# A third state buffer and a new order of scan and products on VectorE, in a kernel that overlaps a state-space layer, attention and experts

**Trace summary.** One profiled execution on the slowest core, in us unless ns is written; L12 is line 12 of the kernel. 1 busy time (PEld: TensorE's weight loads), 2 busy tenths in 40 slices (PEclk: granted clock), 3 DMA queues, 4 the chain that ended last, 5 costly groups with the idle time before them and its releaser, 6 DMA issues. The chain is left out here.

```text
span 1948.3 us, 21291 instructions
## 1 busy us (share of the span) xinstructions
PE 1553.8 (80%) x7346; PEld 991.0 (51%) x7346; DVE 1550.3 (80%) x2279; ACT 1298.7 (67%) x2331; POOL 350.4 (18%) x420
## 2 busy tenths in 40 slices
PE   5455346874688899879987899888988888999998
PEld 2111022542255565656565665555554655677776
DVE  2599899969998988899898989898898999623220
ACT  2534433873387768786787768776778775677776
POOL 0000100221012122121122112222122221222212
PEclk9566558995798999989998999899998998999999
DMA  3055844695468667776588667876687776733334
GB/s 89 5 120 106 167 99 95 120 193 108 86 124 168 130 127 151 151 151 129 117 159 158 125 125 154 161 140 117 138 156 136 152 149 130 133 66 74 67 69 84
DMA packets 86698, 240.06 MB, mean 123 GB/s; under 512 B 7565, under 2 KB 34240, under 8 KB 67520
## 3 DMA queue, kind: packets, MB, share of 16 engines
q0 software_dynamic: 58320, 223.37, 60.4%
q1 hardware_dynamic: 28272, 15.34, 2.7%
HBM read 11.14 MB, written 4.19 MB: 8 GB/s over the span
## 5 line engine op out<-in xcount | busy, mean ns | idle before, releaser
L854 DVE TENSOR_TENSOR_SCAN hs<-dA,hs 128x1024 f32<-128x1024 f32 x256 | 572.5, 2278 | 4.3 <-ACT dA L540 1.2
L1196 PE MATMUL ffn_bank<-fnT,w1s 128*128 128x512 f32 x928 | 495.1, 653 | 74.2 <-ACT wout_tmp L576 42.3
L1208 PEld LDWEIGHTS ffn_bank<-w2s,hid 128*128 128x128 f32 x3328 | 422.1, 199 | 30.6 <-issue 22.0
L1208 PE MATMUL ffn_bank<-w2s,hid 128*128 128x128 f32 x3328 | 421.8, 282 | 0.0
L1156 PE MATMUL bc_bank<-bcs,sel 96*128 96x512 bf16 x512 | 224.8, 446 | 230.3 <-DVE hs L865 188.4
L844 DVE TENSOR_TENSOR hs<-du,bc_bank 128x1024 f32<-128x1024 f32 x256 | 301.6, 1214 | 73.7 <-DMA ypost<-hs 42.4
L584 ACT ACTIVATE hid<-ffn_bank 128x512 f32<-128x512 f32 x464 | 266.0, 598 | 139.7 <-PE ffn_bank L1196 138.4
L438 POOL DMA_DIRECT2D xres<-wout_tmp x256 | 241.3, 1001 | 611.8 <-ACT wout_tmp L576 572.2
L1196 PEld LDWEIGHTS ffn_bank<-fnT,w1s 128*128 128x128 f32 x928 | 183.1, 206 | 288.4 <-issue 146.0
L865 DVE TENSOR_TENSOR hs<-hs,bc_bank 128x1024 f32<-128x1024 f32 x256 | 301.9, 1218 | 21.2 <-PE bc_bank L1156 17.4
L576 ACT ACTIVATE wout_tmp<-ffn_bank,wt 128x128 f32<-128x128 f32 x832 | 235.1, 382 | 89.5 <-PE ffn_bank L1208 87.0
(11 more groups left out here) (155 smaller groups left out, 1351.4 us busy)
## 6 DMA issues: line engine op xcount, KB each, us to landing
ypost<-hs POOLq DMA_DIRECT2D x128, 1024.0 KB, 7.3
xres<-wout_tmp POOLq DMA_DIRECT2D x256, 256.0 KB, 5.6
delta<-du POOLq DMA_DIRECT2D x14, 1024.0 KB, 7.3
delta<-soft POOLq DMA_DIRECT2D x7, 1024.0 KB, 12.7
piX<-in_x SPq DMA_DIRECT2D x8, 512.0 KB, 6.1
xres<-in_x SPq DMA_DIRECT2D x8, 512.0 KB, 6.1
out<-xres SPq DMA_DIRECT2D x8, 512.0 KB, 3.2
w1s<-in_w SPq DMA_DIRECT2D x1, 1024.0 KB, 6.5
```

The source lines that it names most:

```text
L854: last = nc.vector.tensor_tensor_scan(h[:, dh, :], dA[(n + q) % 3][:, dh, :], h[:, dh, :], 0.0, ALU.mult, ALU.add)
L1196: nc.tensor.matmul(ffn_bank[bank][:, :], w1s[:, e, fc * P:(fc + 1) * P], fnT[f][:, th * BANK:(th + 1) * BANK], start=True, stop=True).then ...
L1208: last = nc.tensor.matmul(ffn_bank[bank][:, tb * C:(tb + 1) * C], hid[:, v, fc, tb * P:(tb + 1) * P], w2s[:, e, fc, :], start=(fc == 0), s ...
```

**Old kernel.**

| | before |
|---|---|
| time, median of 3 runs | 1950.69 us |
| profiled execution: its time / its span | 1950.03 us / 1948.3 us |
| PE busy | 1553.8 us (80%) |
| VectorE (DVE) busy | 1550.3 us (80%) |
| ScalarE (ACT) busy | 1298.7 us (67%) |
| granted TensorE clock, share of full speed | 0.88 |

**Task.**

```python
delta = softplus(xp[..., :1] * dt_w[:, 0] + dt_b)
Bm, Cm = xp[..., 1:1 + d_state], xp[..., 1 + d_state:]
dA = exp(delta[..., None] * A)                        # A = -exp(A_log), 16 states
dBx = delta[..., None] * Bm[:, :, None, :] * xs[..., None]
h = dA_t * h + dBx_t                                  # over t, a scan
y_t = einsum('bdn,bn->bd', h, C_t)
y = (ys + xs * D) * silu(z);  out = y @ out_w.T + residual
...
x = x + ssm(layernorm(x))
x = x + experts(layernorm(x))
x = x + attention(layernorm(x))
x = x + experts(layernorm(x))
```

**Modification.** There are three state buffers and one du. VectorE multiplies the first state's du with B ahead of the loop; then, for state n, it scans, multiplies state n+1's du with B, and multiplies state n with C, across the border of two rows too. The order in which TensorE spreads B and C follows; a unit runs 3 spreads ahead in the new order, 1 before. The softplus's temporary is now the tile that the attention uses for its weights and squares (`aux`), so its logarithm moves to the end of slot A1, behind the attention's output projection, and the order of the three additions to delta changes. Some DVE steps of the chains in between stand elsewhere relative to scan and products.

```diff
-        du = [sb(f"du{i}", [P, DH, T]) for i in range(2)]
+        du = sb("du", [P, DH, T])
...
-        hs = [sb(f"hs{i}", [P, DH, T]) for i in range(2)]
+        hs = [sb(f"hs{i}", [P, DH, T]) for i in range(3)]
...
-        wch = sb("wch", [P, T])
-        wsq = sb("wsq", [P, T])
+        aux = sb("aux", [P, 2, T])
+        wch, wsq = aux[:, 0, :], aux[:, 1, :]
...
+        def b_use(j, th):
+            return th if j == 0 else 2 * TH * j - TH + th
+        def c_use(j, th):
+            return 2 * TH * j + (2 * TH if j < NS * NB - 1 else TH) + th
...
             def add_delta(b, q, part):
-                if part == 0:
-                    pool.wait_ge(soft_ready, b + 1)
-                else:
+                if part > 0:
                     pool.wait_ge(delta_added, 16 * (3 * (b - 1) + part))
-                if part == 2:
-                    pool.wait_ge(rest_signed, b)
-                src = soft if part == 1 else du[q]
+                pool.wait_ge((m_act, soft_ready, rest_signed)[part], b if part == 2 else b + 1)
+                src = soft if part == 0 else aux
                 nc.gpsimd.dma_start(delta[q][:, :, :], src[:, :, :], accum_op=ALU.add).then_inc(delta_added, 16)
...
             def sum_states(b, q, n):
-                pool.wait_ge(bc_free, 1 + BC_USES * b + 2 * TH * (n + 1))
+                pool.wait_ge(bc_free, 1 + c_use(j, TH - 1) + 1)
-                nc.gpsimd.dma_start(ypost[q][:, :, :], hs[n % 2][:, :, :], accum_op=ALU.add).then_inc(hc_added, 16)
+                nc.gpsimd.dma_start(ypost[q][:, :, :], hs[j % 3][:, :, :], accum_op=ALU.add).then_inc(hc_added, 16)
...
+            def prep_log(b, i):
                 act.wait_ge(m_act, b + 1)
-                nc.scalar.activation(du[q][:, :, :], soft[:, :, :], ACT.Ln, bias=1.0).then_inc(soft_ready, 1)
+                if has(i, 2):
+                    act.wait_ge(side_full, side_use(i, S_AOUT[TH - 1]) + 1)
+                nc.scalar.activation(aux[:, :, :], soft[:, :, :], ACT.Ln, bias=1.0).then_inc(soft_ready, 1)
...
                     if experts:
                         weigh_expert(i, f, g, 3)
+                    if slot == "A1" and p:
+                        prep_log(i + 1, i)
...
             def prep_one(b, q):
-                    dve.wait_ge(delta_added, 16 * (3 * (b - 1) + 1))
+                    dve.wait_ge(delta_added, 16 * (3 * (b - 1) + 2))
...
             def times_b(b, q, n):
-                if j >= 2:
-                    dve.wait_ge(hc_added, (j - 1) * 16)
+                if j >= 3:
+                    dve.wait_ge(hc_added, (j - 2) * 16)
...
                 for s, slot in enumerate(SLOTS):
-                    state(times_b, n0)
+                    state(scan, n0)
                     if mslot == "A2" and m:
                         norm(a_step, xm, i, LN_FFN2)
...
                     if mslot == "A3" and m:
                         route_top(a_step, i, 1)
-                    state(scan, n0)
+                    state(times_b, n0 + 1)
...
                     state(times_c, n0)
...
                     if mslot == "A1" and m:
                         weigh(a_step, i)
-                    state(times_b, n1)
+                    state(scan, n1)
                     if mslot == "A0" and m:
                         head_weights(a_step, i)
                     if slot == "B1" and h:
                         norm(h_step, xh, i, LN_FFN1)
-                    state(scan, n1)
+                    if slot == "A0" and p:
+                        prep_low(i + 1, q1, 1)
+                    if slot == "A3" and p:
+                        prep_du(i + 1, q1)
+                    state(times_b, n1 + 1)
                     if slot == "B0" and p:
                         prep_norm(m_step, i + 1, q1)
...
-                pe.wait_ge(bc_free, 1 + BC_USES * b + max(u - 2, 0))
+                pe.wait_ge(bc_free, 1 + max(u - 2, 0))
...
-            AHEAD = 1
+            AHEAD = 3
```

More of the change, by code:

```diff
@@ L233, in hybrid_kernel @@
         N_LOADS = 16
-        BC_USES = 2 * TH * NS
+        SPREADS = 2 * TH * NS * NB
         P_CONV = TH
@@ L409, in add_delta @@
             def add_delta(b, q, part):
-                if part == 0:
-                    pool.wait_ge(soft_ready, b + 1)
-                else:
+                if part > 0:
                     pool.wait_ge(delta_added, 16 * (3 * (b - 1) + part))
-                if part == 2:
-                    pool.wait_ge(rest_signed, b)
-                src = soft if part == 1 else du[q]
+                pool.wait_ge((m_act, soft_ready, rest_signed)[part], b if part == 2 else b + 1)
+                src = soft if part == 0 else aux
                 nc.gpsimd.dma_start(delta[q][:, :, :], src[:, :, :], accum_op=ALU.add).then_inc(delta_added, 16)
             def sum_states(b, q, n):
+                j = NS * b + n
                 if n == 0:
                     pool.wait_ge(yinit, b + 1)
-                pool.wait_ge(bc_free, 1 + BC_USES * b + 2 * TH * (n + 1))
-                if NS * b + n > 0:
-                    pool.wait_ge(hc_added, 16 * (NS * b + n))
-                nc.gpsimd.dma_start(ypost[q][:, :, :], hs[n % 2][:, :, :], accum_op=ALU.add).then_inc(hc_added, 16)
+                pool.wait_ge(bc_free, 1 + c_use(j, TH - 1) + 1)
+                if j > 0:
+                    pool.wait_ge(hc_added, 16 * j)
+                nc.gpsimd.dma_start(ypost[q][:, :, :], hs[j % 3][:, :, :], accum_op=ALU.add).then_inc(hc_added, 16)
             def add_expert(i, f, g, v):
@@ L513, in prep_soft @@
                 nc.scalar.activation(soft[:, :, :], soft[:, :, :], ACT.Exp, scale=-1.0).then_inc(m_act, 1)
+            def prep_log(b, i):
                 act.wait_ge(m_act, b + 1)
-                nc.scalar.activation(du[q][:, :, :], soft[:, :, :], ACT.Ln, bias=1.0).then_inc(soft_ready, 1)
+                if has(i, 2):
+                    act.wait_ge(side_full, side_use(i, S_AOUT[TH - 1]) + 1)
+                nc.scalar.activation(aux[:, :, :], soft[:, :, :], ACT.Ln, bias=1.0).then_inc(soft_ready, 1)
             def sign_rest(b, q):
                 act.wait_ge(soft_one, b + 1)
-                nc.scalar.activation(du[q][:, :, :], du[q][:, :, :], ACT.Copy, scale=-1.0).then_inc(rest_signed, 1)
+                nc.scalar.activation(aux[:, :, :], aux[:, :, :], ACT.Copy, scale=-1.0).then_inc(rest_signed, 1)
             def prep_end(b, q):
@@ L535, in decay @@
                 j = NS * b + n
[L537 to L540, removed]
+                if j >= 3:
+                    act.wait_ge(scanned, j - 2)
+                nc.scalar.activation(dA[j % 3][:, :, :], delta[q][:, :, :], ACT.Exp,
                                      scale=Aneg[:, n:n + 1]).then_inc(dA_ready, 1)
@@ L629, in _ @@
             prep_soft(0, 0)
+            prep_log(0, 0)
             silu_set()
@@ L823, in prep_one @@
                 else:
-                    dve.wait_ge(delta_added, 16 * (3 * (b - 1) + 1))
-                nc.vector.tensor_scalar(du[q][:, :, :], soft[:, :, :], 1.0, -1.0, ALU.add, ALU.add).then_inc(soft_one, 1)
+                    dve.wait_ge(delta_added, 16 * (3 * (b - 1) + 2))
+                nc.vector.tensor_scalar(aux[:, :, :], soft[:, :, :], 1.0, -1.0, ALU.add, ALU.add).then_inc(soft_one, 1)
             def prep_du(b, q):
@@ L831, in prep_du @@
                     dve.wait_ge(delta_added, 48 * b)
-                nc.vector.tensor_tensor(du[q][:, :, :], delta[q][:, :, :], ypost[q][:, :, :], ALU.mult).then_inc(du_ready, 1)
+                nc.vector.tensor_tensor(du[:, :, :], delta[q][:, :, :], ypost[q][:, :, :], ALU.mult).then_inc(du_ready, 1)
                 dve.wait_ge(du_ready, b + 1)
@@ L836, in times_b @@
                 j = NS * b + n
-                if j >= 2:
-                    dve.wait_ge(hc_added, (j - 1) * 16)
+                if j >= 3:
+                    dve.wait_ge(hc_added, (j - 2) * 16)
                 for th in range(TH):
                     cols = slice(th * BANK, (th + 1) * BANK)
-                    u = 2 * TH * n + th
-                    dve.wait_ge(bc_full, BC_USES * b + u + 1)
-                    nc.vector.tensor_tensor(hs[n % 2][:, :, cols], du[q][:, :, cols],
+                    u = b_use(j, th)
+                    dve.wait_ge(bc_full, u + 1)
+                    nc.vector.tensor_tensor(hs[j % 3][:, :, cols], du[:, :, cols],
                                             bc_bank[u % 3][:, :].unsqueeze(1).to_broadcast([P, DH, BANK]),
@@ L849, in scan @@
                 j = NS * b + n
-                h = hs[n % 2]
-                dve.wait_ge(bc_free, 1 + BC_USES * b + 2 * TH * n + TH)
+                h = hs[j % 3]
+                dve.wait_ge(bc_free, 1 + b_use(j, TH - 1) + 1)
                 dve.wait_ge(dA_ready, j + 1)
                 for dh in range(DH):
-                    last = nc.vector.tensor_tensor_scan(h[:, dh, :], dA[(n + q) % 3][:, dh, :], h[:, dh, :], 0.0,
```

(40 more changed lines are left out.)

**Forecast.** VectorE was taken to bound the loop over rows, so its idle time there counts. 1950.7 - 42 (state buffer waits) + 20 (late attention steps) = 1928.7, so 1929 us, range 1902 to 1957 us.

**Outcome.** Slower: a run takes 7.3% more time than it did.

| | after |
|---|---|
| time, median of 4 runs | 2090.22 us (2088.83 to 2093.38) |
| ratio to the kernel before, from all runs of both and not from the two medians | 1.0734, 95% interval 1.0716 to 1.0752 |
| profiled execution: its time / its span | 2089.24 us / 2087.4 us |
| PE / DVE / ACT busy | 1585.5 / 1538.8 / 1296.6 us |
| granted TensorE clock, share of full speed | 0.859 |

What follows compares the result with a forecast made beforehand.

Steps and rivals of the forecast that it cites:

- the wait for state buffers goes, worth 42 us: VectorE's product with B waits for its state buffer until a sum lands in ypost; nearly all 42 us should go.
- the waits for spreads stay, as there are still three banks and four products in a row: VectorE's waits for TensorE's spreads, 13.3 us in 400 us, stay, with four products in a row between scans.
- the steps reaching VectorE a scan late cost 20 us in all: Attention's turn, logits and projection come about a scan later; waits grow to 2 to 5 us in each of six rows.
- the moved logarithm fits where ScalarE waits anyway: On ScalarE, the softplus's moved logarithm falls into time when ScalarE waits anyway; no cost in the sum.
- The strongest way to the other side, 1991 us: Three attention steps each cost VectorE a whole 4.56 us scan in six rows, 82 us; slower had chance 0.14.

**Why the prediction was wrong.**

The kernel was to be faster, 1929 us, and took 2090.22. The main cause of the 7.3% is VectorE's new order of scan, next product with B and product with C, with the chains' steps at new places in between. With the same three state buffers, one du and shared tile, and the logarithm added first, the old order took 1925.24 us and the new one 2022.82 us when a unit of TensorE ran one spread ahead in both: 98 us for the order. With two spreads ahead the new order took 2003.99 us, and with three, as in the change, 2037.59: 112 us. The second cause is the order of the three additions to delta, 53 us with three spreads ahead: with the logarithm added second the kernel took 2090.22 us, with it added first 2037.59. So the 139.5 us between the two medians are 25.5 won by the buffers together with the softplus part, 112.4 lost by the new order, and 52.6 lost by the additions.

Point by point:

- *That the wait for state buffers goes, worth 42 us.* It went: 42.4 us before, none after. But it was not worth its length. With three state buffers, one du and the moved softplus in the old order, the kernel took 1925.24 us, a ratio of 0.9882 to the kernel before, and its span was 24.1 us shorter; 18.5 of the 42.4 us came back as waits for spreads, because a product that no longer waits for its buffer waits for its PSUM bank.
- *That the waits for spreads stay, as there are still three banks and four products in a row.* Near enough in the sum, 48.5 us before and 57.5 after, but they changed places: the product with C waited 52.0 us for spreads in place of 17.4, and the product with B 5.5 in place of 31.1. The 13.3 us in 400 us that the prediction named were those of the product with B alone; the one with C had 6.3 more in that stretch. With one spread ahead in the new order the two waited 192.9 us together.
- *That the steps reaching VectorE a scan late cost 20 us in all.* This step failed, and 112 us stand in its place. The mechanism was seen: some units of TensorE now wait for a product that stands behind the scan. It was priced for three attention steps, and for these the size was about right: VectorE's wait for the attention's logits grew by 23.5 us (13.6 before, 37.1 after), that for its turned weights by 7.2 (7.6 and 14.8), and that for its projection fell by 2.4 (14.4 and 12.0). But TensorE takes its work in program order, so that everything else in those units came late too, above all the z product and so dA (51.8 us of the scan's waiting, 1.2 before) and the high part of B and C (77.1, 39.0 before). With one spread ahead in place of three, the waits for dA, for that high part and for the logits fell to 0.3, 29.9 and 13.6 us, which shows that TensorE's lateness had made them.
- *That the moved logarithm fits where ScalarE waits anyway.* This term, put at nothing, failed as well, and 53 us stand in its place. The logarithm did not hold ScalarE's dA back: moved alone, in the old order, it left the scan's wait for dA at 0.4 us. The cost was on another engine. The logarithm became the second of three chained additions, and VectorE may rewrite the tile only when that one has landed; in one row the addition was issued at 862.30 us and took 12.68 us, and VectorE stood 6.98 us. Over seven rows that is 50.8 us, 0.5 before.
- *The strongest way to the other side, 1991 us.* It took the same gate, with a whole scan of delay for each of three attention steps, 82 us. The attention's own waits did not grow so much; the steps that it left out, and the second addition, brought the kernel to 2090.

A wait does not always cost its length. The softplus part alone, put into the old order, made a wait of 47.2 us and cost 23 us of time, since the state buffers' wait fell by 20.2 us meanwhile.

Why no lead (the number of spreads that a unit runs ahead) suits the new order is shown in part. With three spreads ahead, TensorE waits 307.8 us for the product with B behind the scan, and what ScalarE and VectorE need of it is late. With one, TensorE reaches some of the chains' steps before VectorE has done them, and stands there with the next spreads behind it: it waited 38.8 us for the residual sum (13.6 before) and 20.1 us for the normalized tile (4.6 before). With two, these two waits are 10.4 and 4.6 us, the products still wait 120.6 us for spreads, and what holds the spreads back there stays open. In each of the runs in the new order, moreover, TensorE waited 70 to 79 us for ScalarE to take the experts' hidden sums out of PSUM, 46.3 in the old order with the same buffers and 31.8 before; that was not followed up.

From one scan to the next, the old order has the product with C and then the next one with B; the new order only swaps these two, and moves the chains' steps against them. No run separates the swap from the moves, or shows which of the moved steps costs how much. Not tried, and so open, is whether the new order would do with the chains' steps laid out anew for it.

**What to carry to other kernels.**

When the steps of the bottleneck engine's loop change places, each wait of another engine on one of them moves with it, and everything that this engine has in program order behind that wait moves too: price the whole queue behind the gate, down to what comes back to the bottleneck, not only the step that the gate protects. More buffers can be had without a new order (here 1925.24 us against 1950.69); measure them alone first. When a chained sequence of additions is reordered, look for who waits on the n-th of them, not only for who makes it.

**What the runs showed of the hardware.**

TensorE's pauses cost clock as well. In the new kernel it stood 4.40 us before a spread, and that spread took 0.61 us and the expert's output behind it 3.32 us, where the next ones took 0.38 and 1.95 us (start us, us; TensorE's timeline after):

```profile
881.78 0.61 PE L1178 MATMUL bc_bank<-bcs,sel 96*128 96x512 bf16 x1 [4.40 <-DVE hs L857]
882.18 3.32 PE L1230 MATMUL ffn_bank<-w2s,hid 128*128 128x128 f32 x16
...
886.64 0.38 PE L1178 MATMUL bc_bank<-bcs,sel 96*128 96x512 bf16 x1
886.86 1.95 PE L1230 MATMUL ffn_bank<-w2s,hid 128*128 128x128 f32 x16
```

The granted clock behind this pause was 0.50, the lower of its two levels, from 882 to 885 us, and 1.00, the upper one, from 886 to 890. Over the run it was 0.859, 0.88 before, and the same 7346 matmuls were busy for 31.7 us more. The Trainium skill, "TensorE: Matmul & The Clock Gate", part 1 ("The HAM clock gate"), names two states of the clock, 1.2 GHz for an idle engine and 2.4 GHz for a busy one. The rows agree, with 0.50 behind the pause and 1.00 four microseconds on. Here, then, a longer wait for VectorE also made TensorE slower when it started again; how much of the 7.3% that made was not measured apart.
